# Two reorderings in a two-layer decoder kernel: rotation of queries and keys a tile ahead with its evictions shared out anew, and step 1 of the second attention loop

**Trace summary.** The page is one execution under the profiler, slowest core; times in us unless marked ns, Lnnn a source line. Parts: engine busy times, 40 slices in busy tenths (PEclk is TensorE's granted clock), DMA queues, the critical chain, the costliest instruction groups (busy, mean ns, idle before and its releaser), DMA issues.

```text
span 1533.4 us, 25763 instructions
## 1 busy us (share of the span) xinstructions
PE 1428.3 (93%) x7720; PEld 1215.8 (79%) x7720; DVE 935.9 (61%) x1846; ACT 597.1 (39%) x1301; POOL 788.9 (51%) x869
## 2 busy tenths in 40 slices
PE   7898789899999999999978999999999999999958
PEld 6555687688888888888767889888898989898845
DVE  7777785566665656657553574646556564656544
ACT  4774562433343433334223343434333343424311
POOL 2912353756556655655354563736464655646330
PEclk9999899999999999999999999999999999999978
DMA  4100351677777867777732664655647474746640
GB/s 157 49 1 15 137 179 56 216 255 233 247 227 251 262 215 239 241 247 250 240 111 82 204 220 152 201 168 171 199 146 230 135 234 141 235 132 211 194 129 28
DMA packets 200462, 269.85 MB, mean 176 GB/s; under 512 B 12594, under 2 KB 144050, under 8 KB 199890
## 3 DMA queue, kind: packets, MB, share of 16 engines
q1 hardware_dynamic: 200402, 269.12, 54.8%
HBM read 167.36 MB, written 101.71 MB: 175 GB/s over the span
## 4 chain that ended last, share of the span: by engine, by line
PE 79%; DVE 9%; issue 5%; ACT 3%; DMA 3%; POOL 1%; ACTq 0%; SPq 0%; POOLq 0%; DVEq 0%
PE bank L863 20%; PE bank L747 17%; PE bank L748 16%; PE bank L749 16%; PE bank L1882 3%; PE bank L1909 2%; PE bank L837 1%; DVE negm L1046 1%; DMA moved<-PR 1%; DMA PD<-moved 1%; ACT P L1562 1%; PE bank L1815 1%; PE bank L1788 1%; PE bank L1732 1%; POOL PR L1177 1%
## 5 line engine op out<-in xcount | busy, mean ns | idle before, releaser
L1177 POOL TENSOR_SCALAR PR<-PR,lrec 128x768 f32<-128x768 f32 x256 | 234.1, 915 | 448.4 <-DVE lrec L1059 448.4
L863 PE MATMUL bank<-PT,V 128*128 128x256 f32 x1536 | 364.2, 388 | 24.2 <-issue 23.4
L863 PEld LDWEIGHTS bank<-PT,V 128*128 128x128 f32 x1536 | 290.8, 195 | 64.1 <-issue 26.8
L1067 DVE STREAM_TRANSPOSE PT<-PD 128x768 f32<-128x768 f32 x256 | 248.4, 971 | 50.2 <-DMA PD<-moved 48.3
L953 ACT ACTIVATE PR<-bank,nmx,qsc 128x768 f32<-128x768 f32 x128 | 127.1, 993 | 291.2 <-DVE nmx L1051 287.2
L957 ACT ACTIVATE PR<-bank,negm 128x768 f32<-128x768 f32 x128 | 115.5, 902 | 253.5 <-DVE negm L1054 248.2
L747 PE MATMUL bank<-KTh,qTh 128*128 128x512 f32 (+1 forms) x512 | 187.5, 366 | 13.9 <-ACT PR L953 5.6
L748 PE MATMUL bank<-KTl,qTh 128*128 128x512 f32 (+1 forms) x512 | 173.1, 338 | 0.0
L749 PE MATMUL bank<-KTh,qTl 128*128 128x512 f32 (+1 forms) x512 | 172.7, 337 | 0.0
L1054 DVE TENSOR_REDUCE negm<-bank 128x1 f32<-128x768 f32 x128 | 121.3, 948 | 29.4 <-PE bank L749 27.1
L1046 DVE TENSOR_REDUCE negm<-bank 128x1 f32<-128x768 f32 x128 | 121.0, 946 | 15.7 <-PE bank L749 14.5
(11 more groups left out here) (255 smaller groups left out, 2989.0 us busy)
## 6 DMA issues: line engine op xcount, KB each, us to landing
moved<-PR SPq DMA_DIRECT2D x256, 384.0 KB, 2.9
PD<-moved SPq DMA_DIRECT2D x256, 384.0 KB, 3.6
WQraw<-in_wq SPq DMA_DIRECT2D x64, 256.0 KB, 3.9
WOraw<-in_wo SPq DMA_DIRECT2D x64, 256.0 KB, 4.1
WKVraw<-in_wkv SPq DMA_DIRECT2D x16, 512.0 KB, 4.6
GUraw<-in_gu SPq DMA_DIRECT2D x8, 896.0 KB, 5.2
WDraw<-in_wd SPq DMA_DIRECT2D x7, 512.0 KB, 3.3
C2raw<-in_ctx SPq DMA_DIRECT2D x1, 2048.0 KB, 10.7
```

The lines of the kernel that those rows point to most:

```text
L863: ins = pe.matmul(m[:, 0:2 * P], V[:, base + k, :], PT[:, i % 2, k, :], start=(k == 0), stop=(k == KT6 - 1))
L1067: v.transpose(dst.rearrange("p k (c j) -> p c k j", c=4), PD[:, t % 4, :].rearrange("p (c k i) -> p c k i", c=4, i=32))\
L1177: pool.tensor_scalar(PR[:, t % 4, :], PR[:, t % 4, :], lrec[:, t % 4:t % 4 + 1], 1.0, ALU.mult, ALU.mult).then_inc(s.pn, 1)
```

**Starting point.**

| | before |
|---|---|
| median of three runs | 1533.97 us (1529.96 to 1534.49) |
| the profiled execution: its own time, its span | 1535.21 us, 1533.4 us |
| mean granted clock of TensorE | 0.975 |
| busy: TensorE matmul, weight load, VectorE, GpSimd, ScalarE | 93%, 79%, 61%, 51%, 39% |
| chain of waits, share of TensorE | 79% |
| TensorE busy from 24 to 50 us, the stage with the rotation | 21.86 of 26.00 us |
| TensorE busy from 760 to 1490 us, mostly the second loop | 685.63 of 730.00 us |

**Reference program.**

```python
# x (2, 256, 512); all in float32
x = x + L0_attn(layernorm(x))     # 32 query heads, 8 key heads of 16, rotated, causal
x = x + L0_xattn(layernorm(x))    # product with a quantised context
x = x + L0_ffn(layernorm(x))
x = x + L1_attn(layernorm(x))     # first loop: 8 key heads of 128, 4 query heads for each
x = x + L1_xattn(layernorm(x))    # second loop: the same shape, rms norms, 768 keys per batch
x = x + L1_ffn(layernorm(x))

def L0_attn(X):
    Q = apply_rope((X @ Wq).reshape(2, 256, 32, 16)); K = apply_rope((X @ Wk).reshape(2, 256, 8, 16))
    ...                            # causal softmax, product with V, projection with Wo
def L1_xattn(latents):
    kv = concatenate([context, latents], axis=1)
    q = rms_norm(latents @ Wq, q_norm_w)
    k = rms_norm(kv @ Wk, k_norm_w); v = kv @ Wv
    probs = softmax((q @ k.T) / sqrt(128)); out = probs @ v
    return out @ Wo
```

**Change tried.** In the first stage VectorE keeps one of six evictions of a tile (turn 3) where it had two (turns 1 and 3); ScalarE takes five. TensorE projects two tiles ahead, not one. VectorE rotates tile t+1 before the eviction of tile t, and splits it behind that eviction. In the plan of the loops the "q" items enter their step behind the "pv" items, which alters the order only where both stand at one step: step 1 of the second loop, where "pv" now comes ahead of "q".

```diff
-ACT_TURNS = (0, 2, 4, 5)
-DVE_TURNS = (1, 3)
+ACT_TURNS = (0, 1, 2, 4, 5)
+DVE_TURNS = (3,)
@@ attention_plan
-    for h in range(REP):
-        late[q_steps[h]].append(("q", h, int(h == 0)))
     for c in range(n_ktr):
...
     for p in range(NQT // 2):
         s = 2 * p + LAG + 2
         late[s % NQT].append(("pv", p, -(s // NQT)))
+    for h in range(REP):
+        late[q_steps[h]].append(("q", h, int(h == 0)))
@@ ScalarE
             projected(0)
+            projected(1)
             for t in range(NT):
...
-                if t + 1 < NT:
-                    projected(t + 1)
+                if t + 2 < NT:
+                    projected(t + 2)
                 for i in ACT_TURNS:
@@ TensorE
             project0(0)
+            project0(1)
             for t in range(NT):
-                if t < NT - 1:
-                    project0(t + 1)
+                if t < NT - 2:
+                    project0(t + 2)
                 turn_qk(t)
@@ VectorE
             for t in range(NT):
+                if t + 1 < NT:
+                    rotated(t + 1)
                 for i in DVE_TURNS:
                     n = 6 * t + i
-                    if i == DVE_TURNS[-1] and t + 1 < NT:
-                        rotated(t + 1)
-                        split_qk(t + 1)
                     v.wait_ge(kq_tr, n + 1)
                     v.tensor_copy(QT[:, 4 * i:4 * i + 4, t * P:(t + 1) * P],
                                   PS[n % 4].rearrange("p (k n) -> p k n", n=P)).then_inc(kq_dve, 1)
+                if t + 1 < NT:
+                    split_qk(t + 1)
```

**After the run.** Slower: a run takes 1.4% more time than it did.

The changed kernel is slower by 1.4%: 1554.82 us against 1533.39 us (medians of four runs each; ratio 1.014, 95% interval 1.0111 to 1.017). The forecast was 1528.0 us.

A forecast was written before the change was run, and what follows sets the result against it. TensorE was taken to bound the second loop; 1534.0 - 7.2 (waits closed) + 1.2 (given back), with nothing net in the first stage, made 1528.0 us, range 1522.0 to 1534.5.

The forecast's parts named there:

- in the first stage I count nothing net: First stage: the 3.36 us wait before the last turns goes, two gaps replace it and one of 0.75; within 2 us either way.
- the 1.87 us of the old trace: First stage: time for split and copies, from 41.86 to 43.73 us, that the turns of tiles 2 and 3 must each await.
- two gaps of 2.1 us on TensorE: First stage, turns of tiles 2 and 3: each waits 1.87 us for split and copies plus an estimated 0.2 us.
- slow transposes behind them: First stage, TensorE: slow transposes possible after each gap before the turns of tiles 2 and 3; no size of their own.
- the 2 us allowed: First stage: the net effect of waits removed and gaps added was put within 2 us either way.
- the seven holes: Second loop, step 1: the product fills the projection's wait for the keys' low part in seven of eight iterations, 7 x 1.03 = 7.2 us.
- what comes back: Second loop, step 1: the product no longer stands between projection and sum of squares; 1.2 us allowed in all for what isn't covered.
- The feared 1.5 us each time: Second loop: sum of squares waits 1.5 us as in the iteration without a product, losing 7 x 0.5 = 3.5 us.
- strongest way: Second loop's sum of squares waits, 3.5 us lost, plus 2 us in the first stage: 1539.5 us; chance of slower 0.09.

**Why the prediction was wrong.**

**The cause of the slower time.** VectorE's rotation and split of the last tiles ran into long instructions of GpSimd. With GpSimd's work held back until the last split, and everything else of the change in place, the kernel took 1527.14 us; the changed kernel took 1554.82. So the collision costs 27.7 us (27.3 when each is taken against the kernel before that was measured beside it), more than the whole difference from the kernel before. In the trace eight instructions of VectorE between 38 and 70 us took 30.4 us where they take 4.2 us without GpSimd, 26.2 us more; the first scores start 26.1 us later than before. The kernel before, with two of GpSimd's long instructions moved ahead and nothing else altered, took 1548.2 us.

**How the change brought it about.** GpSimd waits in its queue for the eviction of the last projection. Projecting two tiles ahead brings that eviction forward (GpSimd starts at 35.07 us, before at 38.23), and the new place of the split, behind an eviction, puts the splits of the last two tiles later (with GpSimd held back they start at 36.33 and 42.75 us, before at 34.98 and 41.86). GpSimd's instructions of 2 to 7 us, which before began just as the last split ended (43.63), now lie on two tiles. The delay feeds itself: each held instruction pushes the next ones on to GpSimd's next and longer ones, here up to the steps of 7.1 us on the context. Most of GpSimd's work isn't needed early: it ends at 78.8 us in the changed kernel, and there the output weights that it prepares are first used by a matmul at 156.3 us and the context at 170.3. Only its copies of the values are wanted sooner (with GpSimd held back they are ready at 47.2 us and first used at 62.3).

**The step that failed.** The prediction said "in the first stage I count nothing net", and put the split with its copies at the 1.87 us of the old trace, for two gaps of 2.1 us on TensorE. With GpSimd on the same tiles split and copies took 7.7 us on the third tile (37.32 to 45.04) and 14.3 us on the last (55.73 to 70.07), and the two gaps were 7.83 and 20.27 us. The duration was read as a property of the instructions; it held only for the company they had. The sum listed the three engines of the diff and left out the fourth, whose start the diff moves through a semaphore. The old trace had signs of it. GpSimd's eight small copies of values took 4.40 us beside VectorE's rotation and split; with GpSimd held back they take 1.66. And at its start, where both engines split the projection weights, two such instructions of VectorE took 4.76 us from 10.67 us on; in the changed trace one that starts 0.17 us ahead of GpSimd's takes 0.95.

**What was right in the first stage.** The two gaps were put at 2.1 us and measured 1.94 each without the collision, and slow transposes behind them came too (4.48 us for a tile's 24 at a granted clock of 0.62, against 2.78 us at 1.00 ahead of the first gap). Together they start the scores at 49.79 us against 48.94: within the 2 us allowed. So the new order on TensorE, ScalarE and VectorE neither gains nor loses much by itself. With all of the change and no collision the kernel takes 1527.14 us, and with the order of the loop alone 1527.97.

**The second loop.** At step 1 the query projection waited for the low part of the keys (each float32 value is split into a high and a low part), and the product of probabilities and values now stands ahead of it. The prediction put the seven holes that this closes at 7.2 us, and at 1.2 us what comes back because the sum of squares now follows its projection directly: 6.0 us in all. That order alone gave 5.0 us (1527.97 against 1532.97), and 7.0 us in the loop of its trace. There both terms were larger than forecast. From the start of the score tile to the item behind it a step 1 takes 1.16 us where it took 2.43 or a little more, 7 x 1.27 = 8.9 us; from there to the score tile behind the sum of squares it takes 7.61 us where it took 7.31, 7 x 0.30 = 2.1 us. The wait that the profile lists, 8.2 us in 8 times before and 0.3 after, is shorter than the whole hole. So the mechanism was right, and that the sum came so near is in part luck, since both terms were too small. The feared 1.5 us each time, 10.5 in all, didn't come.

**The route to a slower end.** The prediction gave 0.09 to a slower kernel and named as its strongest way a sum of squares that waits longer and slow transposes, 1539.5 us. The slower end came by another way, 15.3 us beyond that.

The Trainium skill, "SBUF — State Buffer", section "Who interferes with whom", states what was missing: a VectorE instruction with two SBUF inputs contends with a GpSimd instruction that reads SBUF, one that runs in a two-port mode contends with GpSimd too, and the one that comes second is blocked. The trace agrees: two-input instructions took 4.71 and 4.91 us and a cast from SBUF to SBUF 7.09, while the copy from PSUM at 55.13 us, between two of them, took its usual 0.68. It shows GpSimd blocked too: its instruction at 46.90 us took 3.25 us, where two of its kind take 4.09 together with GpSimd held back, and the two-input instruction of VectorE that ran meanwhile, at 47.50 us, took its usual 0.81. Read beside the old trace, that page would have made the collision a rival with a price in rows: GpSimd's next instructions there last 1.90, 4.53 and 7.1 us.

**What to carry to other kernels.**

When a change moves a semaphore, list every engine that waits on it, and look at what those engines run next and beside whom; a duration of VectorE holds only while GpSimd's instructions don't cover it. Work of GpSimd that is needed late can be gated on the end of VectorE's critical stretch, not on the data it needs (27.7 us here for one added wait), or cut into short instructions (22.8 us with each cut in four: 1532.0 us against 1554.82). Where two items of a plan stand at one step, put first the one whose bank and inputs have long been free (5.0 us here).

**What the runs showed of the hardware that was not expected.**

VectorE's two-input instructions didn't wait for the whole of GpSimd's 7 us instructions. In the changed kernel the one at 64.77 us took 4.91 us and needs 0.69 itself, so it was held to about 69.0, while GpSimd's ran from 64.64 to 71.72. The one at 50.41 was held to about 54.7, and GpSimd's ran from 50.13 to 57.45. The cast at 57.65, with one input, was held about to the end of the 7.22 us. Beside GpSimd's shorter instructions the two-input ones were held nearly to the end as well: the one at 38.07 to about 39.7, where GpSimd's ended at 39.82, and the one at 40.27 to about 44.6, where it ended at 44.71. That GpSimd had read all its input of a 7 us instruction after some 4.5 us, and was only writing from then on, would fit, but it was not tried. The page of the Trainium skill named above ("SBUF — State Buffer") has the second comer blocked for the whole instruction of the first; the cast agrees, and for the two-input instructions beside the 7 us ones these rows decide otherwise.

GpSimd's time for one scalar instruction on 128x2048 float32 depends on the operations: in the kernel with GpSimd held back one with two multiplications took 1.91 us, two with multiply and add 4.09 together, and two with add and maximum 14.19. So which instruction VectorE meets counts for more than how many elements it has.
